# A gather of 128 table rows, split into 127 rows by GpSimd and one row by SyncE

## The chip, the cores and the metric

One core of one Trainium2 chip. The metric is the device time of one execution in microseconds (us); lower is better. The time before is the median of three runs.

## What is computed

A recommendation network over a batch of 2048 samples with 26 categorical features. Every sample's feature picks one row of 64 floats (256 bytes) from that feature's table of 12,500 rows; then a linear and a pairwise-product part feed a small network:

```python
emb = tables[arange(26)[None, :], inputs]          # 2048 x 26 x 64, fp32
lz = emb.reshape(B, 26 * 64) @ lin_w + lin_b       # 2048 x 256
delta = einsum('bfe,of->boe', emb, inner_w)        # 2048 x 256 x 64
lp = sqrt(sum(delta * delta, axis=-1))             # 2048 x 256
h = relu(concat([lz, lp], axis=1) @ w1 + b1)       # 2048 x 32
y = sigmoid(h @ w2 + b2)                           # 2048 x 1
```

All is fp32. The table rows that are picked amount to 2048 x 26 = 53,248 rows of 256 bytes, 13.6 MB.

## The kernel before, in words

**Tiles.** The 2048 samples are cut into 16 tiles of 128. A tile has 64 samples of each half of the batch (`h`). The 128 partitions of the gathered tile stand for two halves of the features (u = 0, 1: features 0 to 12 and 13 to 25) times 64 samples, so the gather for one place `(c, h)`, with c in 0 to 12, fetches 128 table rows, one per partition: 64 samples of feature c and 64 of feature 13 + c. A tile has 13 x 2 = 26 such places. The 13 columns c form four blocks (`BLOCKS`, line 47): 4, 4, 4 and 1, so 8, 8, 8 and 2 gathers.

**Row numbers.** VectorE turns raw indices into row numbers of the flattened table, `idx_row` (`rows_of`, lines 385 to 394), first for tile 0 alone, then for the other 15 tiles; each raises `rows_ready`.

**GpSimd (lines 182 to 207).** After building an identity matrix it does nothing but gather: for each tile, block, column and half one indirect DMA (line 204) from the table into `emb[s][:, c, h, :]`, where s = t % 2 (two slots). Its completion adds 16 to `gathered[s][k]`. From the third tile on it waits for `tile_turned`: TensorE must have transposed the tile that used the slot. In the tiles of `LENT` (4, 8 and 12) the last column's gathers go to a buffer of their own, `lent[i]`, and the one for h = 1 is left out (lines 201 to 203).

**SyncE (lines 159 to 180).** It loads indices and weights; then it stands in for these three gathers: for each lent tile and each of 128 partitions it loads the row number into a register (line 173, eight at a time, `AHEAD`) and issues a DMA of one table row of 256 bytes (line 176). These have no slot to wait for. At the end it waits for `sig_ready` and stores the output.

**TensorE (lines 209 to 319).** Preparation first: it folds lin_w and w1 into one matrix (lines 233 to 249). Then per tile, in an order written out by hand (lines 277 to 319): `turn(t, 0)`, `turn(t, 1)`, `linear(t, 0)`, `turn(t, 2)`, `linear(t, 1)`, `turn(t, 3)`, the products of feature pairs in four steps (`gram`, line 295), `linear(t, 2)`, `linear(t, 3)`, the weighted sums of pairs (line 307), the small network (lines 313 and 318). A `turn` (lines 251 to 262) waits for the block's gathers, for `gathered[s][k]` to reach `landed(t, k)`, in a lent tile for all 128 single rows as well, then for the copy that frees `turned`; it transposes each column and raises `tile_turned`.

**ScalarE and VectorE** copy what TensorE leaves in PSUM: the turned blocks in turn (line 324), the pair products (line 334), and the steps between the last matmuls (lines 376, 446, 452).

Of the kernel before, what the change touches and what calls it, by code (L numbers as in the profile page):

```python
# [5 lines left out]
def product_network_kernel(  # L6
# [25 lines left out]

    B, F = r_inputs.shape
    _, V, E = tables.shape
    O = inner_w.shape[0]
    HID = w1.shape[1]
    P = 128
    TILES = B // P
    HB = P // 2
    FH = F // 2  # L40
# [6 lines left out]
    BLOCKS = [range(c, min(c + CH, FH)) for c in range(0, FH, CH)]  # L47
# [2 lines left out]
    STEP_B = QUAD * GROUPS  # L50
    STEPS = HB // STEP_B
    GRAMS = 2
    LENT = (4, 8, 12)
    AHEAD = 8
    LENT_C, LENT_H = FH - 1, 1

    def landed(t, k):

        return sum(16 * (2 * len(BLOCKS[k]) - (k == len(BLOCKS) - 1 and v in LENT)) for v in range(t % BUF, t + 1, BUF))
    BUF = 2  # L60
    HALF_F = BANK // HID

    table_rows = tables.rearrange("f v e -> (f v) e")
# [5 lines left out]
    with ctx:  # L69
        def sb(name, shape, dt=fp32):  # L70
            return ctx.enter_context(nc.sbuf_tensor(name, shape, dt))

        def sem(name):
            return ctx.enter_context(nc.semaphore(name))
# [7 lines left out]
        idx_row = sb("idx_row", [P, TILES, 2, FH], u32)  # L82
        feat_no = sb("feat_no", [P, 2 * FH], i32)
        emb = [sb(f"emb{s}", [P, FH, 2, E]) for s in range(BUF)]
        lent = [sb(f"lent{i}", [P, 2, E]) for i in range(len(LENT))]
        xt = [sb(f"xt{s}", [P, HB, SLOTS]) for s in range(BUF)]
        pairs = [sb(f"pairs{s}", [P, Q, P]) for s in range(BUF)]
        square = sb("square", [P, OH, P])
# [3 lines left out]
        ident = sb("ident", [P, P])  # L92
# [40 lines left out]
        bias_done = sem("bias_done")  # L133
        bias_ready = sem("bias_ready")
        gathered = [[sem(f"gathered{s}_{k}") for k in range(len(BLOCKS))] for s in range(BUF)]
        lent_loaded = [sem(f"lent_loaded{i}") for i in range(len(LENT))]
        tile_turned = sem("tile_turned")
        xt_kept = [sem("xt_kept_act"), sem("xt_kept_dve")]
        gram_done = sem("gram_done")
# [10 lines left out]
        NB = len(BLOCKS)  # L150
# [4 lines left out]
        def load_indices(eng, fh, tiles, loaded):  # L155
            eng.dma_start(idx_raw[fh * HB:(fh + 1) * HB, tiles, :, :],
                          idx_dram[:, tiles, :, fh * FH:(fh + 1) * FH]).then_inc(loaded, 16)

        @block.sync
        def _(sp):  # L160
            load_indices(sp, 0, slice(0, 1), idx_loaded[0])
            sp.wait_ge(pads_zero, 1)
            sp.dma_start(inner_sb[:, :, 0:F], inner_w.rearrange("(p h) f -> p h f", h=OH)).then_inc(inner_loaded, 16)
            sp.dma_start(lin_sb[:, :, :], lin_dram).then_inc(lin_loaded, 16)
            for fh in range(2):
                for h in range(2):
                    sp.dma_start(idx_raw[fh * HB:(fh + 1) * HB, 1:, h, :],
                                 idx_dram[:, 1:, h, fh * FH:(fh + 1) * FH]).then_inc(idx_loaded[1], 16)

            sp.wait_ge(rows_ready, 2)  # L170
            for i, t in enumerate(LENT):
                for p0 in range(0, P, AHEAD):
                    rows = [sp.value_load(idx_row[p:p + 1, t, LENT_H, LENT_C:LENT_C + 1])
                            for p in range(p0, p0 + AHEAD)]
                    for p, row in enumerate(rows, p0):
                        sp.dma_start(lent[i][p:p + 1, LENT_H, :],
                                     table_rows[bass.ds(row, 1), :]).then_inc(lent_loaded[i], 16)
            sp.wait_ge(sig_ready, 1)
            sp.dma_start(out_dram, y_sig[:, :]).then_inc(out_stored, 16)
            sp.wait_ge(out_stored, 16)  # L180

        @block.gpsimd
        def _(pool):
            for fh in range(2):
                nc.gpsimd.iota(feat_no[fh * HB:(fh + 1) * HB, :].rearrange("p (h c) -> p h c", h=2),
                               [[0, 2], [1, FH]], base=fh * FH, channel_multiplier=0).then_inc(feat_ready, 1)
            pool.wait_ge(feat_ready, 2)
            nc.gpsimd.memset(ident[:, :], 0.0).then_inc(ident_zero, 1)
            pool.wait_ge(ident_zero, 1)
            nc.gpsimd.affine_select(out=ident[:, :], in_=ident[:, :], compare_op=ALU.not_equal, fill=1.0,  # L190
                                    base=0, pattern=[[-1, P]], channel_multiplier=1).then_inc(ident_ready, 1)
            for t in range(TILES):
                s = t % BUF
                if t < 2:
                    pool.wait_ge(rows_ready, t + 1)
                if t >= BUF:
                    pool.wait_ge(tile_turned, (t - BUF + 1) * NB)
                for k, chunks in enumerate(BLOCKS):
                    for c in chunks:
                        for h in range(2):  # L200
                            if t in LENT and (c, h) == (LENT_C, LENT_H):
                                continue
                            dst = lent[LENT.index(t)][:, h, :] if t in LENT and c == LENT_C else emb[s][:, c, h, :]
                            nc.gpsimd.indirect_dma_start(  # L204
                                dst, None, table_rows,
                                bass.IndirectOffsetOnAxis(ap=idx_row[:, t, h, c:c + 1], axis=0)
                            ).then_inc(gathered[s][k], 16)

        @block.tensor
        def _(pe):  # L210
# [39 lines left out]

            def turn(t, k):
                s, n = t % BUF, t * NB + k
                pe.wait_ge(gathered[s][k], landed(t, k))
                if t in LENT and LENT_C in BLOCKS[k]:
                    pe.wait_ge(lent_loaded[LENT.index(t)], P * 16)
                if n >= 1:
                    pe.wait_ge(xt_kept[(k - 1) % 2], (n - 1) // 2 + 1)
                for i, c in enumerate(BLOCKS[k]):
                    src = lent[LENT.index(t)] if t in LENT and c == LENT_C else emb[s][:, c, :, :]
                    last = nc.tensor.transpose(turned[:, i * P:(i + 1) * P],  # L260
                                               src[:, :, :].rearrange("p h e -> p (h e)"), ident[:, :])
                last.then_inc(tile_turned, 1)

            def linear(t, k):
# [12 lines left out]
            for t in range(TILES):  # L277
                s = t % BUF
                turn(t, 0)
                turn(t, 1)  # L280
                linear(t, 0)
                turn(t, 2)
                linear(t, 1)
                turn(t, 3)
                pe.wait_ge(xt_kept[1], (t + 1) * NB // 2)
                for step in range(STEPS):
# [4 lines left out]
                    for g in range(GROUPS):  # L291
                        b0 = step * STEP_B + g * QUAD
                        for h in range(2):
                            rows = slice(h * E, (h + 1) * E)
# [186 lines left out]
```

## Time and profile before

| | |
|---|---|
| median of 3 runs | 544.3 us (543.01 to 544.51) |
| the profiled execution | 542.46 us |
| its span | 540.7 us |
| TensorE's mean granted clock | 0.718 of full speed |
| GpSimd busy | 391.0 us (72%) |
| TensorE busy (matmul / weight load) | 358.4 / 311.2 us |
| VectorE, ScalarE busy | 178.5, 171.2 us |
| DMA | 20,840 packets, 16.36 MB, mean 30 GB/s |

An engine's busy time is the time in which its instructions ran. The profile also gives the chain that ended last, which is followed back from the last instruction by what released each; the groups of instructions by source line, with the idle time ahead of them and its releaser; the waits; and a timeline. "issue" is time in which an engine waited for nothing that the profile shows. SPq is SyncE's queue, where DMAs are issued; a DMA's row gives the time of issuing it, not of moving data. For a gather on GpSimd the row gives the time that GpSimd itself was at work.

### The profile page before, as it was taken

To read this page: it belongs to the slowest core of one execution; us is meant where nothing else is said; L and a number is where in the kernel's file an instruction comes from. 1 tells how busy PE (TensorE), PEld (TensorE's weight loads), DVE (VectorE), ACT (ScalarE), POOL (GpSimd) and SP (SyncE) were. 2 spreads that over 40 slices of the span, in tenths; PEclk is the share of its full clock that TensorE was granted. 3 is DMA by queue.
4 is the path that set the end of the run, shared out by engine and by line. 5 is a ranking of instruction groups with operands and counts; after the bars stand their busy time and mean duration, and the time that the engine had idled before them with its cause. 6 is when DMAs were issued, how large, how long until landed. Compare 5 with 4: busy or idle time off the path is not lost.

```text
span 540.7 us, 10740 instructions
## 1 busy us (share of the span) xinstructions
PE 358.4 (66%) x3654; PEld 311.2 (58%) x3654; DVE 178.5 (33%) x630; ACT 171.2 (32%) x580; POOL 391.0 (72%) x421
## 2 busy tenths in 40 slices
PE   1798777774746758397574958747396675629646
PEld 0597666663635648286463847646385564628535
DVE  3501516161612316151140614305061241605224
ACT  1201625151513305061241514215161341505124
POOL 6777777777777777777777777777777777777730
PEclk9999978785865756557685585768558675855878
DMA  8222222222221222222222222222212222121210
GB/s 164 26 29 27 29 28 28 29 28 28 28 27 29 28 29 27 28 28 29 27 29 28 27 26 28 28 27 29 27 27 27 28 28 26 28 27 29 28 15 2
DMA packets 20840, 16.36 MB, mean 30 GB/s; under 512 B 12514, under 2 KB 14178, under 8 KB 20786
## 3 DMA queue, kind: packets, MB, share of 16 engines
q0 software_dynamic: 13216, 13.56, 19.6%
q1 hardware_dynamic: 6912, 2.05, 1.9%
q8 instruction: 29, 0.48, 0.4%
q14 instruction: 25, 0.20, 0.1%
q10 hardware_dynamic: 658, 0.07, 0.1%
HBM read 15.64 MB, written 0.01 MB: 29 GB/s over the span
## 4 chain that ended last, share of the span: by engine, by line
POOL 71%; issue 23%; DVE 2%; PE 2%; DMA 1%; POOLq 0%; ACT 0%; DVEq 0%
POOL emb L204 71%; DVE pairs L334 1%; PE sums L307 1%; POOL lent L204 1%; DMA emb<-in_L_rec_tables_dram,idx_row 0%; DMA idx_raw<-in_r_inputs_dram 0%; PE head L269 0%; PE turned L260 0%; POOLq L69 0%; PE gram L295 0%; PE head L313 0%; DVE square L446 0%; ACT lp L376 0%; PE sums L318 0%; DVE xt L324 0%
## 5 line engine op out<-in xcount | busy, mean ns | idle before, releaser
L204 POOL DMA_INDIRECT emb<-in_L_rec_tables_dram,idx_row x410 | 387.2, 944 | 126.8 <-issue 124.7
L334 ACT COPY pairs<-gram 26x56 f32<-26x56 f32 (+1 forms) x512 | 122.7, 240 | 65.2 <-PE gram L295 58.2
L334 DVE COPY pairs<-gram 26x56 f32<-26x56 f32 (+1 forms) x512 | 127.7, 249 | 38.0 <-PE gram L295 29.8
L295 PE MATMUL gram<-xt 64*128 64x104 f32 x1024 | 102.5, 367 | 31.9 <-DVE pairs L334 24.0
L260 PE MATMUL turned<-ident,emb 128*128 128x128 f32 x205 | 52.3, 391 | 105.8 <-DMA emb<-in_L_rec_tables_dram,idx_row 90.6
L295 PEld LDWEIGHTS gram<-xt 64*128 64x128 f32 x1024 | 92.6, 269 | 42.2 <-ACT pairs L334 30.3
L269 PE MATMUL head<-xt,fold 64*32 64x64 f32 x1664 | 101.1, 287 | 0.0
L260 PEld LDWEIGHTS turned<-ident,emb 128*128 128x128 f32 x205 | 32.1, 191 | 115.9 <-DMA emb<-in_L_rec_tables_dram,idx_row 101.8
L269 PEld LDWEIGHTS head<-xt,fold 64*32 64x32 f32 x1664 | 89.3, 146 | 13.5 <-issue 13.5
L324 ACT COPY xt<-turned 128x512 f32<-128x512 f32 x32 | 32.7, 1021 | 189.2 <-PE turned L260 189.2
L324 DVE COPY xt<-turned 128x512 f32<-128x512 f32 (+1 forms) x32 | 22.2, 695 | 207.9 <-PE turned L260 207.9
L307 PE MATMUL sums<-pairs,ww 128*128 128x128 f32 x448 | 56.9, 287 | 3.1 <-DVE pairs L334 2.8
L307 PEld LDWEIGHTS sums<-pairs,ww 128*128 128x128 f32 x448 | 54.3, 201 | 6.4 <-ACT pairs L334 6.4
L376 ACT ACTIVATE lp<-square 128x256 f32<-128x256 f32 x16 | 6.7, 416 | 69.8 <-DVE square L446 69.8
L446 DVE TENSOR_SCALAR square<-sums 128x256 f32<-128x256 f32 x16 | 6.8, 424 | 59.8 <-PE sums L307 59.8
L246 PEld LDWEIGHTS head<-w_sb,linT 128*128 128x128 f32 x104 | 22.3, 333 | 0.0
L246 PE MATMUL head<-w_sb,linT 128*128 128x32 f32 x104 | 22.2, 400 | 0.0
L313 PE MATMUL head<-lp,w_sb 128*32 128x64 f32 x128 | 10.1, 222 | 15.4 <-ACT lp L376 15.4
L313 PEld LDWEIGHTS head<-lp,w_sb 128*32 128x32 f32 x128 | 7.6, 109 | 18.5 <-ACT lp L376 18.5
L452 DVE TENSOR_SCALAR hid<-head,hid_bias 32x64 f32<-32x64 f32 x32 | 7.4, 267 | 18.8 <-PE head L313 18.8
L318 PE MATMUL sums<-w_sb,hid 33*128 33x1 f32 x32 | 6.1, 257 | 8.9 <-DVE hid L452 8.9
L318 PEld LDWEIGHTS sums<-w_sb,hid 33*128 33x128 f32 x32 | 4.7, 184 | 11.5 <-DVE hid L452 11.5
(39 smaller groups left out, 50.1 us busy)
## 6 DMA issues: line engine op xcount, KB each, us to landing
emb<-in_L_rec_tables_dram,idx_row POOLq DMA_INDIRECT x410
lent<-in_L_rec_tables_dram SPq DMA_DIRECT2D x384, 0.2 KB
lin_sb<-in_L_rec_lin_w_dram SPq DMA_DIRECT2D x1, 1664.0 KB, 8.8
idx_raw<-in_r_inputs_dram SPq DMA_DIRECT2D x4, 48.8 KB, 7.3
w_sb<-in_L_rec_w_dram ACTq DMA_DIRECT2D x1, 64.0 KB
lent<-in_L_rec_tables_dram,idx_row POOLq DMA_INDIRECT x3
inner_sb<-in_L_rec_inner_w_dram SPq DMA_DIRECT2D x1, 26.0 KB, 2.6
idx_raw<-in_r_inputs_dram SPq DMA_DIRECT2D x1, 6.5 KB, 2.1
```

The lines of the kernel that those rows point to most:

```text
L204: nc.gpsimd.indirect_dma_start(dst, None, table_rows, bass.IndirectOffsetOnAxis(ap=idx_row[:, t, h, c:c + 1], axis=0)).then_inc(gathered[s ...
L246: last = nc.tensor.matmul(head[bk][:, col * HID:(col + 1) * HID], linT[:, f, oh, :, :].rearrange("p r e -> p (r e)"), w1_sb[:, oh, :], sta ...
L260: last = nc.tensor.transpose(turned[:, i * P:(i + 1) * P], src[:, :, :].rearrange("p h e -> p (h e)"), ident[:, :])
L269: nc.tensor.matmul(head[h][0:HID, 0:HB], fold[rows, f, :], xt[s][rows, :, f], start=(f == 0), stop=False)
L295: last = nc.tensor.matmul(gram[n % GRAMS][:, h, g * K:(g + 1) * K], xt[s][rows, b0:b0 + QUAD, :].rearrange("p b f -> p (b f)"), xt[s][rows ...
L307: last = nc.tensor.matmul(sums[:, oh * P:(oh + 1) * P], ww[:, q, oh, :], pairs[s][:, q, :], start=(q == 0), stop=(q == Q - 1))
L313: last = nc.tensor.matmul(head[h][0:HID, 0:HB], w1_sb[:, OH + oh, :], lp[:, oh, h * HB:(h + 1) * HB], start=False, stop=(oh == OH - 1))
L318: nc.tensor.matmul(sums[:, y_col + t:y_col + t + 1], hid[:, :], w2_sb[:, :], start=True, stop=True).then_inc(y_done, 1)
L324: return copy(dst, turned[:, 0:len(chunks) * P].rearrange("p (c u b) -> p c u b", u=2, b=HB))
L334: last = copy(dst[:, :, first:first + STEP_B - j:QUAD, :], src[j * SLOTS:j * SLOTS + F, :, :, j, l * Q:l * Q + nf])
L446: nc.vector.tensor_scalar(square[:, :, :].rearrange("p h b -> p (h b)"), sums[:, 0:OH * P], 0.0, None, ALU.max).then_inc(square_kept, 1)
L452: last = nc.vector.tensor_scalar(hid[0:HID, h * HB:(h + 1) * HB], head[h][0:HID, 0:HB], hid_bias[:, :], 0.0, ALU.add, ALU.max)
```

## The change

From the second tile on (`FIRST_ALONE = 1`) each of GpSimd's gathers takes partitions 0 to 126 (`ALONE = 127`), and the row of partition 127 is fetched by SyncE, one DMA of 256 bytes per place: 26 for each of 15 tiles, 390 in all. SyncE now writes into the slot `emb[s]` that GpSimd fills as well, so from the third tile on it waits for `tile_turned` as GpSimd does; its row numbers are loaded a block at a time (8, 8, 8, 2). A `turn` waits for the gathers of its block and for the block's single rows, which have semaphores of their own, `alone_loaded[s][k]`. The lent tiles go, with their buffers, semaphores and the function `landed`: all 16 tiles have their 26 gathers on GpSimd, 416 where there were 413. The first tile's gathers still take 128 rows.

```diff
--- before.py
+++ after.py
@@ -50,14 +50,16 @@
     STEP_B = QUAD * GROUPS
     STEPS = HB // STEP_B
     GRAMS = 2
-    LENT = (4, 8, 12)
-    AHEAD = 8
-    LENT_C, LENT_H = FH - 1, 1
-
-    def landed(t, k):
-
-        return sum(16 * (2 * len(BLOCKS[k]) - (k == len(BLOCKS) - 1 and v in LENT)) for v in range(t % BUF, t + 1, BUF))
     BUF = 2
+    FIRST_ALONE = 1
+    ALONE = P - 1
+
+    def rounds(t):
+
+        return t // BUF + 1
+
+    def alone_rounds(t):
+        return len([v for v in range(t % BUF, t + 1, BUF) if v >= FIRST_ALONE])
     HALF_F = BANK // HID
 
     table_rows = tables.rearrange("f v e -> (f v) e")
@@ -82,7 +84,6 @@
         idx_row = sb("idx_row", [P, TILES, 2, FH], u32)
         feat_no = sb("feat_no", [P, 2 * FH], i32)
         emb = [sb(f"emb{s}", [P, FH, 2, E]) for s in range(BUF)]
-        lent = [sb(f"lent{i}", [P, 2, E]) for i in range(len(LENT))]
         xt = [sb(f"xt{s}", [P, HB, SLOTS]) for s in range(BUF)]
         pairs = [sb(f"pairs{s}", [P, Q, P]) for s in range(BUF)]
         square = sb("square", [P, OH, P])
@@ -133,7 +134,7 @@
         bias_done = sem("bias_done")
         bias_ready = sem("bias_ready")
         gathered = [[sem(f"gathered{s}_{k}") for k in range(len(BLOCKS))] for s in range(BUF)]
-        lent_loaded = [sem(f"lent_loaded{i}") for i in range(len(LENT))]
+        alone_loaded = [[sem(f"alone_loaded{s}_{k}") for k in range(len(BLOCKS))] for s in range(BUF)]
         tile_turned = sem("tile_turned")
         xt_kept = [sem("xt_kept_act"), sem("xt_kept_dve")]
         gram_done = sem("gram_done")
@@ -168,13 +169,16 @@
                                  idx_dram[:, 1:, h, fh * FH:(fh + 1) * FH]).then_inc(idx_loaded[1], 16)
 
             sp.wait_ge(rows_ready, 2)
-            for i, t in enumerate(LENT):
-                for p0 in range(0, P, AHEAD):
-                    rows = [sp.value_load(idx_row[p:p + 1, t, LENT_H, LENT_C:LENT_C + 1])
-                            for p in range(p0, p0 + AHEAD)]
-                    for p, row in enumerate(rows, p0):
-                        sp.dma_start(lent[i][p:p + 1, LENT_H, :],
-                                     table_rows[bass.ds(row, 1), :]).then_inc(lent_loaded[i], 16)
+            for t in range(FIRST_ALONE, TILES):
+                s = t % BUF
+                if t >= BUF:
+                    sp.wait_ge(tile_turned, (t - BUF + 1) * NB)
+                for k, chunks in enumerate(BLOCKS):
+                    places = [(c, h) for c in chunks for h in range(2)]
+                    rows = [sp.value_load(idx_row[ALONE:P, t, h, c:c + 1]) for c, h in places]
+                    for (c, h), row in zip(places, rows):
+                        sp.dma_start(emb[s][ALONE:P, c, h, :],
+                                     table_rows[bass.ds(row, 1), :]).then_inc(alone_loaded[s][k], 16)
             sp.wait_ge(sig_ready, 1)
             sp.dma_start(out_dram, y_sig[:, :]).then_inc(out_stored, 16)
             sp.wait_ge(out_stored, 16)
@@ -198,12 +202,10 @@
                 for k, chunks in enumerate(BLOCKS):
                     for c in chunks:
                         for h in range(2):
-                            if t in LENT and (c, h) == (LENT_C, LENT_H):
-                                continue
-                            dst = lent[LENT.index(t)][:, h, :] if t in LENT and c == LENT_C else emb[s][:, c, h, :]
+                            rows = P if t < FIRST_ALONE else ALONE
                             nc.gpsimd.indirect_dma_start(
-                                dst, None, table_rows,
-                                bass.IndirectOffsetOnAxis(ap=idx_row[:, t, h, c:c + 1], axis=0)
+                                emb[s][0:rows, c, h, :], None, table_rows,
+                                bass.IndirectOffsetOnAxis(ap=idx_row[0:rows, t, h, c:c + 1], axis=0)
                             ).then_inc(gathered[s][k], 16)
 
         @block.tensor
@@ -250,15 +252,14 @@
 
             def turn(t, k):
                 s, n = t % BUF, t * NB + k
-                pe.wait_ge(gathered[s][k], landed(t, k))
-                if t in LENT and LENT_C in BLOCKS[k]:
-                    pe.wait_ge(lent_loaded[LENT.index(t)], P * 16)
+                pe.wait_ge(gathered[s][k], rounds(t) * 2 * len(BLOCKS[k]) * 16)
+                if t >= FIRST_ALONE:
+                    pe.wait_ge(alone_loaded[s][k], alone_rounds(t) * 2 * len(BLOCKS[k]) * 16)
                 if n >= 1:
                     pe.wait_ge(xt_kept[(k - 1) % 2], (n - 1) // 2 + 1)
                 for i, c in enumerate(BLOCKS[k]):
-                    src = lent[LENT.index(t)] if t in LENT and c == LENT_C else emb[s][:, c, :, :]
                     last = nc.tensor.transpose(turned[:, i * P:(i + 1) * P],
-                                               src[:, :, :].rearrange("p h e -> p (h e)"), ident[:, :])
+                                               emb[s][:, c, :, :].rearrange("p h e -> p (h e)"), ident[:, :])
                 last.then_inc(tile_turned, 1)
 
             def linear(t, k):
```

## Rows read from the trace of the kernel before

**Rows 1.** The page: busy time of each engine; the chain that ended last, by engine and line
```profile
PE 358.4 (66%) x3654; PEld 311.2 (58%) x3654; DVE 178.5 (33%) x630; ACT 171.2 (32%) x580; POOL 391.0 (72%) x421
...
POOL 71%; issue 23%; DVE 2%; PE 2%; DMA 1%; POOLq 0%; ACT 0%; DVEq 0%
POOL emb L204 71%; DVE pairs L334 1%; PE sums L307 1%; POOL lent L204 1%; DMA emb<-in_L_rec_tables_dram,idx_row 0%; DMA idx_raw<-in_r_inputs_dram 0%; PE head L269 0%; PE turned L260 0%; POOLq L69 0%; PE gram L295 0%; PE head L313 0%; DVE square L446 0%; ACT lp L376 0%; PE sums L318 0%; DVE xt L324 0%
```

**Rows 2.** The page, costliest groups: busy, mean ns | idle before, releaser
```profile
L204 POOL DMA_INDIRECT emb<-in_L_rec_tables_dram,idx_row x410 | 387.2, 944 | 126.8 <-issue 124.7
...
L260 PE MATMUL turned<-ident,emb 128*128 128x128 f32 x205 | 52.3, 391 | 105.8 <-DMA emb<-in_L_rec_tables_dram,idx_row 90.6
```

**Rows 3.** The instructions of line 204, ns min/median/max; then GpSimd's waits
```profile
L204 POOL DMA_INDIRECT emb<-in_L_rec_tables_dram,idx_row x410: 940/944/1165, 4.1 to 518.7; - x137
L204 POOL DMA_INDIRECT lent<-in_L_rec_tables_dram,idx_row x3: 940/944/944, 164.2 to 421.4; - x3
...
  issue: 125.6, 412
...
POOL emb L204 <- issue: 124.7, 409, 0.3
POOL emb L204 <- DVE idx_row L393: 2.1, 1, 2.1
```

**Rows 4.** GpSimd's timeline: the first gather, the 27th, and the last (413th)
```profile
4.07 1.11 POOL L204 DMA_INDIRECT emb<-in_L_rec_tables_dram,idx_row  x1 [2.13 <-DVE idx_row L393]
...
36.90 0.94 POOL L204 DMA_INDIRECT emb<-in_L_rec_tables_dram,idx_row  x1 [0.30 <-issue]
...
518.73 0.95 POOL L204 DMA_INDIRECT emb<-in_L_rec_tables_dram,idx_row  x1 [0.30 <-issue]
```

**Rows 5.** The page: DMA queues, and the issues of gathers and single rows
```profile
q0 software_dynamic: 13216, 13.56, 19.6%
q1 hardware_dynamic: 6912, 2.05, 1.9%
...
emb<-in_L_rec_tables_dram,idx_row POOLq DMA_INDIRECT x410
lent<-in_L_rec_tables_dram SPq DMA_DIRECT2D x384, 0.2 KB
```

**Rows 6.** Timeline of the tail, all engines (the last tile)
```profile
516.23 0.94 POOL L204 DMA_INDIRECT emb<-in_L_rec_tables_dram,idx_row  x1 [0.30 <-issue]
...
518.92 1.12 PE L260 MATMUL turned<-ident,emb 128*128 128x128 f32 x4 [6.72 <-DMA emb<-in_L_rec_tables_dram,idx_row]
...
519.97 1.96 PE L269 MATMUL head<-xt,fold 64*32 64x64 f32 x32
...
521.85 0.48 PE L260 MATMUL turned<-ident,emb 128*128 128x128 f32 x1
...
522.79 2.04 PE L295 MATMUL gram<-xt 64*128 64x104 f32 x32 [0.46 <-DVE xt L324]
...
538.82 0.38 SPq L179 DMA_DIRECT2D out_dram<-y_sig  x1
```

**Rows 7.** SyncE's single rows: instructions of lines 173 and 176, ns
```profile
L173 SPq TENSOR_LOAD <-idx_row x384: 260/273/582, 15.2 to 302.2; - x192
...
L176 SPq FUSED_REGOPS  x384: 37/37/51, 17.7 to 305.4; - x192
L176 SPq MOVE lent<-in_L_rec_tables_dram x384: 29/29/42, 17.8 to 305.5; - x192
L176 SPq DMA_DIRECT2D lent<-in_L_rec_tables_dram x384: 224/225/323, 17.9 to 305.6; - x192
```

**Rows 8.** Timeline: the fourth turn of tile 7, and GpSimd's 233rd gather
```profile
264.98 0.48 PE L260 MATMUL turned<-ident,emb 128*128 128x128 f32 x1
...
294.06 0.94 POOL L204 DMA_INDIRECT emb<-in_L_rec_tables_dram,idx_row  x1 [0.30 <-issue]
```

**Rows 9.** TensorE's timeline: the first tile, and the first turn of the second
```profile
49.62 1.08 PE L260 MATMUL turned<-ident,emb 128*128 128x128 f32 x4 [0.74 <-ACT fold L362]
51.90 1.09 PE L260 MATMUL turned<-ident,emb 128*128 128x128 f32 x4 [1.20 <-ACT xt L324]
...
57.75 0.48 PE L260 MATMUL turned<-ident,emb 128*128 128x128 f32 x1
...
74.29 0.66 PE L260 MATMUL turned<-ident,emb 128*128 128x128 f32 x4
```

## The prediction

> **What bounds the kernel now.** I read the chain that ended last first. It gives 71% of the span to GpSimd's gathers and 23% to "issue" [rows 1]: nearly the whole span is one engine issuing one kind of instruction. The costliest groups say which: 410 gathers into emb at 944 ns, with 124.7 us of idle time before them that nothing released but their own issue, and three more into lent [rows 2, 3]. The durations of line 204 (940 to 944 ns, one at 1165) and the waits say that GpSimd never stood waiting for a buffer: its only wait for another engine is 2.1 us at the start [rows 3]. TensorE, by contrast, waits 90.6 us for gathered data [rows 2]. So the time now is a start, a metronome of gathers and a tail.
>
> The metronome: the 27th gather (the first of the second tile) starts at 36.90 us, the 413th and last at 518.73 [rows 4]. That is 386 periods in 481.83 us, 1.2483 us each: 0.944 busy, 0.304 between. The profiled execution took 542.5 us; its span is 540.7, and 1.8 lie around it. The median of the runs shown is 544.3, 1.8 higher; I work out differences in the profiled execution and add them to the median. A measurement of this kernel can tell about 0.3% (1.6 us) from no change.
>
> **The formula.** With g the new period of a 127-row gather and d what the tail grows by: the first tile keeps its 128-row gathers, so 36.90 stands; 15 tiles of 26 gathers follow, so the last starts 389 periods later where it was 386. Time = 544.3 + (389 g - 481.8) + d = 62.5 + 389 g + d.
>
> **Part by part.**
>
> *Three gathers come back.* Before, tiles 4, 8 and 12 each left one gather to SyncE; now all 416 are on GpSimd. Three more at 1.2483: **+3.7 us**, all on the path, as nothing else sets the rhythm [rows 1, 3].
>
> *One row less in 390 gathers.* The trace has no gather of another size. If the price were wholly per row, a row would be 944/128 = 7.4 ns, and 389 of them 2.9 us; if it were wholly fixed, nothing. All 413 have one size, so neither end has a nearer row, and I take the middle, **-1.4 us** (bounds -2.9 and 0). The 0.304 us between gathers I leave as it is. A price that changes by more than a row's share is what the two first rivals are about.
>
> *How the rows land.* The software queue moved 13,216 packets in 413 gathers, 32 each, and used 19.6% of 16 engines' span [rows 5]: 0.196 x 16 x 540.7 / 413 = 4.1 us of engine time for one gather, and 0.26 us of it on each engine if the work lies evenly. Should 127 rows not be spread, a gather lands up to 4.1 - 0.3 = 3.8 us later. Throughput would stand it: 4.1 us of one engine per 1.25 us needs a little over 3 of 16 engines, if successive gathers take different ones. In the middle of the kernel it costs nothing: it is hidden by the 7 us in which TensorE waits anyway each tile [rows 2, 6], and a slot is filled again only a tile (32 us) later. In the tail it shows. The last full block's last gather starts at 516.23 and TensorE turns it at 518.92; the last gather starts at 518.73, and its turn at 521.85 follows TensorE's own linear work closely [rows 6]. Both would move by the 3.8 us, and all behind them (16.8 us to the store at 538.82) with them. So d is between 0 and 3.8; I take the middle, **+1.9 us**.
>
> The Trainium skill (DMA: Bandwidth & Descriptors, Why a DMA increments its semaphore by 16 and not by 1) says that the number of engines is the largest one up to 16 that divides the outer dimension, which makes 127 partitions go to one engine, though it knows direct copies from GpSimd where 127 are spread. By it d would be the 3.8 rather than 0. No row here shows a count that 16 does not divide.
>
> *SyncE's rows.* 384 single rows go, 390 come: 26 for each of 15 tiles, with the same instructions: a load of the index (273 ns), two register operations, the DMA (225 ns) [rows 7]. From 15.2 to 305.8 us 384 of them took 0.757 us each, so a tile costs 26 x 0.757 = 19.7 us, against GpSimd's 32.4. SyncE now waits for the slot as GpSimd does. In a middle tile the fourth turn ends at 265.5 [rows 8]; SyncE is then done with the tile two further on at 285.2, while GpSimd only begins it at 294.1 (its 233rd gather: 9 tiles less two lent ones) [rows 8]. The first one: turns of tile 0 end at 58.2 [rows 9], GpSimd starts tile 2 at 36.9 + 26 x 1.248 = 69.4, SyncE has its first block's 8 rows out by 64.3 and all by 77.9, and TensorE asks for the first block no earlier than 79. Tile 1's rows start at 15.2 at once. Cost 0, covered by 9 us at the thinnest; without that cover up to 19.7 - 9 us a tile would be at stake. Behind SyncE's waits only its own rows and the output store are queued, and the last rows are out some 9 us before GpSimd begins the last tile, so the store isn't held up.
>
> *DMA traffic.* SyncE's queue, 1.9% of the engines now [rows 5], keeps about its number of rows. Cost 0, beside engines that are four fifths free.
>
> *TensorE's waits.* 60 waits more on its queue, in an engine that idles 90.6 us for data [rows 2]. Only the last tile's could count, and its semaphores are long full. Cost 0. The lent tiles and their separate source go: nothing.
>
> **Sum**: 544.3 + 3.7 - 1.4 + 1.9 = **548.5 us**, its own range 544.3 + 0.8 = 545.1 to 544.3 + 7.5 = 551.8.
>
> **The rivals.**
>
> 1. *The gather becomes cheaper by more than a row, so faster.* Place: GpSimd's own work per gather. Each of 413 gathers made 32 packets [rows 5], evenly dealt over 16 engines if the layout of 128 rows is what it looks like; if a good part of the 944 ns and of the 304 ns behind it is spent per DMA engine served, a gather that serves one engine sheds it. Against: no row separates that share. It decides from 389 g below 481.8 - d, so from 9.7 ns less per gather (d = 0) or 19.5 ns (d = 3.8): a small threshold, which is why this gets much weight. Its lower end is TensorE. Tile 0, whose data had all landed, took it from 49.62 to 74.29, 24.7 us, with no wait for data [rows 9]; 49.6 + 16 x 24.7 + 2 for output is 447, and about 450 on the scale of the median. The floor is reached at g = 0.99; the middle between there and break-even is g = 1.11, which gives 62.5 + 431.8 + 3.8 = **498 us**. Chance 0.42, of it 0.02 too small to measure.
>
> 2. *The gather becomes dearer.* Same place: addresses that are now written for 16 engines side by side (8 rows each) would be written one after the other for one, or GpSimd would wait until that engine has room. Bounds: nothing, and 4.1 us per gather, the engine time of an entire gather (about 1650 us). A quarter more on the busy part, my choice near the low end because the gathers of this trace hold so closely to 944 [rows 3], is g = 1.48: 62.5 + 577 + 3.8 = **643 us**. Chance 0.20, half of it below 600 us (g = 1.37).
>
> 3. *Only the landing differs*: price as forecast, all rows of a gather through one engine, 544.3 + 3.7 - 1.4 + 3.8 = **550.4 us**. Chance 0.20, within the forecast's own case, whose 0.36 holds both placements (the other, rows spread as now, 546.6). This is the one that the rule above speaks for, and no trace row contradicts it.
>
> 4. *SyncE is late.* If its rows took longer than now and the slot's wait chained with them, tiles would go at SyncE's pace. It needs over 32.4 us a tile where I find 19.7; at, say, 36 us a tile it would be 544.3 + 15 x 3.6 = **598 us**. Chance 0.02.
>
> That the change doesn't do what it says, that 127 rows are treated just as 128, is the 546.6 above.
>
> **Chances and range.** Forecast's case 0.36 (0.06 of it within 1.6 us: if price and tail both fall near their low ends), rival 1 0.42, rival 2 0.20, rival 4 0.02. Faster 0.40; same 0.06 + 0.02 = 0.08; slower 0.30 + 0.20 + 0.02 = 0.52. The likeliest single result is the forecast, though cases of both signs hold most of the chance; its own range is 545.1 to 551.8. The range for 8 in 10 has to reach into both first rivals: down to 460, leaving out the tenth in which TensorE is nearly the bound, and up to 600, leaving out the dear half of rival 2.
>
> **What would show it.** In the profile after: 416 gathers on line 204 (26 with 128 partitions, 390 with 127). Their median duration decides: 937 to 944 ns is the forecast, 927 or less rival 1, over 960 rival 2; the idle time before them, 0.30 us each, can decide as well. The number of software packets tells the placement: 32 per gather if as now, other sizes and a different number if one engine serves. The time from the last gather's start to the last turn, now 3.1 us, would be near 6.9 if it does. SyncE's DMAs should run to about 480 us, one tile ahead, with waits for turned; TensorE should wait for emb by the software queue and never by a SyncE row. If GpSimd waits for turned, TensorE has become the bound, and rival 1 holds at its floor. The forecast is wrong if the gather's period leaves 1.24 to 1.25 us.

## The result: 1324.7 us, 2.4 times the time before

The change takes 1324.7 us (median of 4 runs, 1323.8 to 1325.7) against 544.1 us, a ratio of 2.435 with a 95% interval of 2.431 to 2.439. The forecast was 548.5 us, with a range of 460 to 600. It was wrong.

**The page of the kernel after** (busy line, DMA queue, chain, the two groups that answer to [rows 1, 2, 5]):

```profile
PE 386.3 (29%) x3654; PEld 333.8 (25%) x3654; DVE 178.8 (14%) x630; ACT 171.5 (13%) x580; POOL 1016.5 (77%) x424
...
q0 software_dynamic: 56992, 16.53, 28.2%
...
POOL 76%; issue 21%; PE 1%; DMA 1%; DVE 0%; POOLq 0%; ACT 0%; DVEq 0%
...
L206 POOL DMA_INDIRECT emb<-in_L_rec_tables_dram,idx_row x416 | 1015.5, 2441 | 282.2 <-issue 279.9
L261 PE MATMUL turned<-ident,emb 128*128 128x128 f32 x208 | 60.2, 432 | 872.1 <-DMA emb<-in_L_rec_tables_dram,idx_row 870.2
```

The same two entries hold the chain as before, GpSimd and its issue, but the gather's mean went from 944 to 2441 ns and the idle time before gathers from 127 to 282 us. TensorE waits 870 us for data where it waited 91. The software queue moved 56,992 packets instead of 13,216, and 16.53 MB instead of 13.56, though it fetched 6 table rows fewer. The first tile's 26 gathers have 32 packets each, as before, which leaves 144 for each of the other 390.

**GpSimd's timeline after**, around the border of the first and the second tile [rows 4]:

```profile
35.69 0.94 POOL L206 DMA_INDIRECT emb<-in_L_rec_tables_dram,idx_row  x1 [0.30 <-issue]
36.94 2.55 POOL L206 DMA_INDIRECT emb<-in_L_rec_tables_dram,idx_row  x1 [0.30 <-issue]
39.79 2.55 POOL L206 DMA_INDIRECT emb<-in_L_rec_tables_dram,idx_row  x1 [0.31 <-issue]
...
54.02 2.55 POOL L206 DMA_INDIRECT emb<-in_L_rec_tables_dram,idx_row  x1 [0.31 <-issue]
61.41 2.54 POOL L206 DMA_INDIRECT emb<-in_L_rec_tables_dram,idx_row  x1 [4.84 <-issue]
```

Two things are to be seen. The first 127-row gather takes 2.55 us where the last 128-row one took 0.94. And the eighth starts 4.84 us after the end of the seventh, where 0.30 is the rule. Such long pauses come 45 times, three a tile, ahead of places 7, 15 and 23 (counted from 0), with a median of 3.67 us and a sum of 167 us. The profile calls them "issue", as nothing it shows released them.

**The sum of the difference**, from these rows. Up to the start of the last gather: 389 gathers x (2.541 - 0.944) = 621 us; pauses 167 - 45 x 0.305 = 153 us; three gathers more, 3.7 us. From there to the last turn it takes 5.5 us where it took 3.1, so 2.4 us more. Together 780 us, against 780.6 between the medians. The profiled executions lie 782.5 us apart, as the work behind the last turn took 1.8 us longer in the one after (more on this in experiment 9).

### The profile page after: what moved, and what is told of

Its sections match the earlier page's. It is cut to its first block, busy times and chain, and to the rows that moved or that the text cites. A ratio compares the mean times of both kernels' runs of the same rounds, so it can differ in the third digit from the quotient of the medians.

```text
span 1323.2 us, 10767 instructions
## 1 busy us (share of the span) xinstructions
PE 386.3 (29%) x3654; PEld 333.8 (25%) x3654; DVE 178.8 (14%) x630; ACT 171.5 (13%) x580; POOL 1016.5 (77%) x424
## 3 DMA queue, kind: packets, MB, share of 16 engines
q0 software_dynamic: 56992, 16.53, 28.2%
## 4 chain that ended last, share of the span: by engine, by line
POOL 76%; issue 21%; PE 1%; DMA 1%; DVE 0%; POOLq 0%; ACT 0%; DVEq 0%
POOL emb L206 76%; PE gram L296 0%; DMA emb<-in_L_rec_tables_dram,idx_row 0%; PE sums L308 0%; POOLq L71 0%; DMA idx_raw<-in_r_inputs_dram 0%; PE head L270 0%; DVE pairs L335 0%; PE head L314 0%; PE turned L261 0%; DVE square L447 0%; ACT lp L377 0%; PE sums L319 0%; DVE xt L325 0%; DVE hid L453 0%
## 5 line engine op out<-in xcount | busy, mean ns | idle before, releaser
L206 POOL DMA_INDIRECT emb<-in_L_rec_tables_dram,idx_row x416 | 1015.5, 2441 | 282.2 <-issue 279.9
L261 PE MATMUL turned<-ident,emb 128*128 128x128 f32 x208 | 60.2, 432 | 872.1 <-DMA emb<-in_L_rec_tables_dram,idx_row 870.2
L261 PEld LDWEIGHTS turned<-ident,emb 128*128 128x128 f32 x208 | 36.9, 212 | 887.3 <-DMA emb<-in_L_rec_tables_dram,idx_row 884.5
L325 ACT COPY xt<-turned 128x512 f32<-128x512 f32 x32 | 32.6, 1020 | 921.0 <-PE turned L261 921.0
L296 PE MATMUL gram<-xt 64*128 64x104 f32 x1024 | 119.9, 413 | 21.6 <-DVE pairs L335 13.1
L296 PEld LDWEIGHTS gram<-xt 64*128 64x128 f32 x1024 | 109.0, 313 | 32.9 <-ACT pairs L335 21.1
L270 PEld LDWEIGHTS head<-xt,fold 64*32 64x32 f32 x1664 | 89.2, 145 | 13.4 <-issue 13.3
```

The lines of the kernel that those rows point to most:

```text
L206: nc.gpsimd.indirect_dma_start(emb[s][0:rows, c, h, :], None, table_rows, bass.IndirectOffsetOnAxis(ap=idx_row[0:rows, t, h, c:c + 1], axis=0)
L261: last = nc.tensor.transpose(turned[:, i * P:(i + 1) * P], emb[s][:, c, :, :].rearrange("p h e -> p (h e)"), ident[:, :])
L270: nc.tensor.matmul(head[h][0:HID, 0:HB], fold[rows, f, :], xt[s][rows, :, f], start=(f == 0), stop=False)
L296: last = nc.tensor.matmul(gram[n % GRAMS][:, h, g * K:(g + 1) * K], xt[s][rows, b0:b0 + QUAD, :].rearrange("p b f -> p (b f)"), xt[s][rows ...
L325: return copy(dst, turned[:, 0:len(chunks) * P].rearrange("p (c u b) -> p c u b", u=2, b=HB))
```

## The experiments

Experiments 2 and 9 give the median of several runs of the kernel; the others are single runs, and what is read from them is far above the 0.3% by which runs of one kernel differ.

### 1. The 127-row gather by itself

```diff
-    FIRST_ALONE = 1
+    FIRST_ALONE = 2
...
-                for k, chunks in enumerate(BLOCKS):
-                    places = [(c, h) for c in chunks for h in range(2)]
...
-                        sp.dma_start(emb[s][ALONE:P, c, h, :],
...
-                if t >= FIRST_ALONE:
-                    pe.wait_ge(alone_loaded[s][k], alone_rounds(t) * 2 * len(BLOCKS[k]) * 16)
```

> 127-row gathers without SyncE's single rows and TensorE's waits for them, from the third tile on (tiles 0 and 1 whole; partition 127 keeps old rows, so the output is not the reference's). Theory A, the price is in the gather itself: 14 x 26 = 364 gathers at 2.54 us busy, the long pauses as after the change, 1324.7 - 25 x (3.24 - 1.25) = 1275 us. Theory B, SyncE's rows or the added waits hold GpSimd up: 944 ns, no pauses, about 548 us.

Measured: 1272.0 us, 127-row gathers at 2.54 us, 42 pauses at the same places. The last 128-row gather, the first 127-row one and the first pause:

```profile
68.15 0.94 POOL L196 DMA_INDIRECT emb<-in_L_rec_tables_dram,idx_row  x1 [0.30 <-issue]
69.40 2.56 POOL L196 DMA_INDIRECT emb<-in_L_rec_tables_dram,idx_row  x1 [0.30 <-issue]
...
92.66 2.54 POOL L196 DMA_INDIRECT emb<-in_L_rec_tables_dram,idx_row  x1 [3.63 <-issue]
```

The price is in the gather; SyncE's rows have no part in it.

### 2. SyncE's rows by themselves

```diff
-                            rows = P if t < FIRST_ALONE else ALONE
+                            rows = P
...
-                        sp.dma_start(emb[s][ALONE:P, c, h, :],
+                        sp.dma_start(spare[s][ALONE:P, c, h, :],
```

> All 416 gathers with 128 rows; SyncE's 390 single rows in step with the tiles as in the change, but into a spare buffer, and TensorE waits for them as in the change. Theory A: only the three gathers that came back show, 544.1 + 3.7 = 547.9 us (546.9 to 548.9), gathers at 944 ns. Theory B (SyncE's rows cost something of their own): above 549 us, with waits of TensorE or GpSimd for them.

Measured (median of 6 runs): 548.1 us against 543.8, ratio 1.0079 (1.006 to 1.0098), so +4.3 us, or 3.3 to 5.3 by the interval, where 3.7 were expected. The groups and the last gather of this run:

```profile
L207 POOL DMA_INDIRECT emb<-in_L_rec_tables_dram,idx_row x416 | 392.9, 945 | 128.6 <-issue 126.2
```

```profile
522.56 0.94 POOL L207 DMA_INDIRECT emb<-in_L_rec_tables_dram,idx_row  x1 [0.30 <-issue]
```

The last gather starts at 522.56, 3.8 us after 518.73 [rows 4]: three periods. The 390 single rows and the waits for them cost nothing that can be told.

### 3. Thirteen sizes in one kernel

```diff
-    ALONE = P - 1
+    ROWS = (128, 128, 126, 125, 124, 122, 120, 112, 96, 64, 127, 113, 121, 119, 32, 128)
...
-                            rows = P if t < FIRST_ALONE else ALONE
+                            rows = ROWS[t]
```

> No single rows; the gathers of tiles 0 to 15 take 128, 128, 126, 125, 124, 122, 120, 112, 96, 64, 127, 113, 121, 119, 32, 128 rows (the rest keep old rows; output not the reference's). Theory A, the price follows the rows per DMA engine r, where the engines in use are the largest divisor of the row count up to 16: busy = 837 + 13.4 r ns through the two known points (r = 8: 944, r = 127: 2541). So 126 (r 9) 958; 125 (25) 1172; 124 (31) 1253; 122 (61) 1655; 120 (8) 944; 112 (7) 931; 96 (6) 917; 64 (4) 891; 127 2541; 113 (113) 2353; 121 (11) 984; 119 (17) 1065; 32 (2) 864 ns; the whole about 669 us. Theory C, every count but the full 128 is written row by row at 20 ns a row: 126 2520, 120 2400, 64 1280, 32 640 ns; the whole about 957 us. Long pauses: in the tile of 127 rows in any case; in that of 113 rows if they follow the number of gathers, not if they follow the number of entries (8 x 114 = 912).

Measured: 682.0 us. The table by stage, one row for each tile from the third (126 rows) to the fifteenth (32 rows), of line 196's gathers alone: window, length, GpSimd's busy time (number), granted clock, DMA share, GB/s:

```profile
69.30:102.70 33.40, 25.46 (x26) 0.80 0.18 27
102.70:141.60 38.90, 30.99 (x26) 0.68 0.14 23
141.60:182.80 41.20, 33.33 (x26) 0.71 0.14 22
182.80:233.90 51.10, 43.11 (x26) 0.63 0.22 19
233.90:267.20 33.30, 25.45 (x26) 0.60 0.18 25
267.20:299.30 32.10, 24.07 (x26) 0.66 0.17 25
299.30:330.90 31.60, 23.70 (x26) 0.66 0.13 21
330.90:362.20 31.30, 23.43 (x26) 0.61 0.09 15
362.20:446.30 84.10, 66.06 (x26) 0.54 0.28 13
446.30:524.50 78.20, 61.21 (x26) 0.54 0.27 13
524.50:558.60 34.10, 26.12 (x26) 0.65 0.18 25
558.60:594.70 36.10, 28.20 (x26) 0.59 0.16 23
594.70:625.10 30.40, 22.45 (x26) 0.67 0.05 9
```

The busy time divided by 26 is that of one gather. In the table below "engines" is the largest divisor of the row count up to 16:

| rows | engines | rows per engine | expected ns | measured ns |
|---|---|---|---|---|
| 126 | 14 | 9 | 958 | 979 |
| 125 | 5 | 25 | 1172 | 1192 |
| 124 | 4 | 31 | 1253 | 1282 |
| 122 | 2 | 61 | 1655 | 1658 |
| 120 | 15 | 8 | 944 | 979 |
| 112 | 16 | 7 | 931 | 926 |
| 96 | 16 | 6 | 917 | 912 |
| 64 | 16 | 4 | 891 | 901 |
| 127 | 1 | 127 | 2541 | 2541 |
| 113 | 1 | 113 | 2353 | 2354 |
| 121 | 11 | 11 | 984 | 1005 |
| 119 | 7 | 17 | 1065 | 1085 |
| 32 | 16 | 2 | 864 | 863 |

Theory A stands, theory C (a price by rows) falls: 113 rows cost 2354 ns and 119 cost 1085. Most of the sizes that leave some engines out lie 20 to 35 ns above the line, so 120 rows cost more than 128. The whole came out 13 us above the 669 expected. About 4 us of it lie in these sizes, and 9 us in the pauses of the 113-row tile (places 8, 16, 24; 3.2 to 3.5 us each), which I had left open. The Trainium skill's rule (DMA: Bandwidth & Descriptors, Why a DMA increments its semaphore by 16 and not by 1) gives the same engine counts. The trace agrees: the records name no engine, but the 126-row gathers made 14 packets of nine rows (2,304 bytes) each, and the 125-row gathers five of 16 rows and five of nine.

### 4. Prime counts

```diff
+    ROWS = (128, 128, 127, 127, 113, 109, 107, 101, 97, 89, 79, 67, 53, 37, 19, 128)
```

> No single rows; the tiles' gathers take 128, 128, 127, 127, 113, 109, 107, 101, 97, 89, 79, 67, 53, 37, 19, 128 rows, prime numbers from the third tile on but for the last (the rest keep old rows; output not the reference's). Theory A, the law holds for counts it was not drawn from: busy = 837 + 13.4 r ns with r the whole count: 109: 2300, 101: 2192, 89: 2031, 79: 1897, 67: 1736, 53: 1548, 37: 1334, 19: 1092 ns, each within 30; with the pauses of the two sizes known the whole is about 934 us, 20 to 60 more if smaller ones pause too. Theory C, a fixed penalty for a single engine (say 1,500 ns) with a small price per row: 19 rows stay above 2,000 ns.

Measured: 937.9 us. The table by stage for the tiles of 109, 101, 89, 79, 67, 53, 37 and 19 rows:

```profile
315.90:385.10 69.20, 59.80 (x26) 0.55 0.28 13
...
453.80:518.70 64.90, 57.02 (x26) 0.55 0.28 13
...
582.30:643.10 60.80, 52.87 (x26) 0.56 0.26 13
643.10:700.40 57.30, 49.40 (x26) 0.62 0.25 12
700.40:753.60 53.20, 45.23 (x26) 0.60 0.23 11
753.60:801.80 48.20, 40.34 (x26) 0.57 0.22 10
801.80:844.50 42.70, 34.79 (x26) 0.58 0.11 8
844.50:881.00 36.50, 28.56 (x26) 0.59 0.07 6
```

That is 2300, 2193, 2033, 1900, 1740, 1552, 1338 and 1098 ns, within 7 ns of the line, which was drawn from two points before. Theory C falls: 19 rows would have stayed above 2,000 ns. So GpSimd's price is 837 ns plus 13.4 ns for each row of the fullest engine.

### 5. The pauses: two semaphores, in turn

```diff
-            ).then_inc(gathered[s][k], 16)
+            ).then_inc(gathered[s][k][h], 16)
```

> The change with the gathers of each block counted on two semaphores, one for each half of the batch, where it had one. The 45 long pauses after the change come ahead of the eighth gather of each 8-gather block. Theory P, the limit is by semaphore: with 4 gathers on each no pause is left, 1324.7 - 45 x 3.4 = 1171 us. Theory R, a common store of addresses is full after some 1,000 entries whatever the semaphore: pauses stay, about 1325 us. Busy time of a gather 2.54 us under both.

Measured: 1196.4 us; the pauses are neither gone nor as they were. GpSimd's timeline at place 7 of the second tile:

```profile
51.14 2.54 POOL L206 DMA_INDIRECT emb<-in_L_rec_tables_dram,idx_row  x1 [0.30 <-issue]
53.98 2.55 POOL L206 DMA_INDIRECT emb<-in_L_rec_tables_dram,idx_row  x1 [0.30 <-issue]
57.48 2.54 POOL L206 DMA_INDIRECT emb<-in_L_rec_tables_dram,idx_row  x1 [0.94 <-issue]
```

0.94 us where it was 4.84; over all 45 pauses the median is 0.80 us where it was 3.67. In the packets' times the paused gather starts 0.97 us (median) after the landing of the gather just before it when a block has one semaphore, and 0.96 us after the landing of the one before that when it has two. So the pause looks like a wait for a gather to land, and which gather it is depends on the semaphores. Both theories as worded missed.

### 6. Four semaphores

```diff
+            ).then_inc(gathered[s][k][(2 * (c - chunks[0]) + h) % 4], 16)
```

> The change with four semaphores for each 8-gather block, two gathers on each (two for the last block). With two semaphores the pauses shrank from 3.67 to 0.80 us, and the paused gather started 0.96 us after the landing of the gather before the last, the last one on its own semaphore. Theory P, the pause is a wait for the earlier gathers on the paused gather's own semaphore: the last one on it is now four back and long landed, so the gap is the common 0.30 us, and the whole 1324.7 - 45 x 3.4 = 1172 us. Theory R, it waits for the gather before the last whatever the semaphore: 0.8 us stay, about 1196 us. Busy time 2.54 us under both.

Measured: 1171.0 us, and no pause. GpSimd's waits (total, times, longest):

```profile
POOL emb L206 <- issue: 126.6, 415, 0.3
```

### 7. A wait more often

```diff
+                        if t >= FIRST_ALONE and c % 2 == 0:
+                            pool.wait_ge(rows_ready, 2)
```

> The change, with a wait that is long fulfilled (rows_ready) put on GpSimd's queue ahead of every fourth gather. The pauses after the change come at places 7, 15 and 23 of each tile, so the count begins anew at the tile's first gather, the one that carries a wait. Theory W, a waiting instruction frees what has landed: no pause, about 1172 us. Theory N, the wait is not what starts the count anew: the 45 pauses stay, about 1325 us.

Measured: 1323.5 us, with 45 pauses at the same places (median 3.66 us). Theory W falls. GpSimd's waits:

```profile
POOL emb L208 <- issue: 277.9, 415, 4.2
```

### 8. Two semaphores, one for each half of a block

The prime sizes had given more places to fit: pauses at 8, 16, 24 with 113 rows (3.5 to 3.6 us), at 9, 17, 25 with 109 and 107 rows (0.8 to 0.9 us), none with 101 rows or fewer. From them came the reading that is in the expectation.

```diff
+            ).then_inc(gathered[s][k][(c - chunks[0]) // 2], 16)
```

> The change with two semaphores for each 8-gather block as in the run with two, but the first four gathers of a block on one and the last four on the other, where they took turns. A reading that fits the pauses so far: just over 1,000 entries per engine are kept (127 rows and one more each: seven gathers fit); when the next doesn't fit, GpSimd waits until all that was issued on the least recently used semaphore has landed. Theory L (that reading): at place 7 this is the first half, last issued at place 3 and long landed, so no pause, 1172 us. Theory P (it waits for its own semaphore): the gather just before it is on it, pauses of 3.7 us, 1325 us. Busy time 2.54 us under both.

Measured: 1172.7 us, no pause. GpSimd's waits:

```profile
POOL emb L206 <- issue: 126.4, 415, 0.3
```

Two semaphores in turn leave 0.8 us, two by halves leave nothing. Theory L stands, as the only one of those tried that fits these kernels. It also accounts for the shorter pauses of the prime sizes. With 109 rows nine gathers of 110 entries fit and the tenth (place 9) doesn't; the least recently used semaphore is then that of the block before, whose last gather was issued two places earlier, so little is left to wait for. By this reading the room is 1,020 to 1,023 entries: ten gathers of 102 fit, eight of 128 don't. Worked through gather by gather, it puts 197 of the 198 pauses of all these kernels at their places. The one it misses is in experiment 3, where a pause at place 7 should have come at 6, behind tiles of smaller gathers. It remains a reading of places and lengths: the account itself stands in no trace.

### 9. More of what the kernel before did

```diff
-    LENT = (4, 8, 12)
+    LENT = (3, 6, 9, 12, 15)
```

> The kernel before with five lent gathers, in tiles 3, 6, 9, 12 and 15, where it had three (SyncE's 640 rows take 640 x 0.757 = 485 us and end near 500 us, before the fourth block of the last tile is due). Theory A, GpSimd's periods are the time: two fewer, 543.8 - 2 x 1.248 = 541.3 us (540.3 to 542.3). Theory S, SyncE's rows come too late in the last tile or earlier: no gain, 543.8 us or above, with TensorE waiting for lent.

Measured (median of 12 runs): 542.8 us against 544.0, ratio 0.998 (0.9971 to 0.999): 1.2 us faster than the kernel before, by half of what was expected. TensorE never waited for lent. What the expectation had wrong is the tail, as the rows of the last tile show:

```profile
515.13 0.94 POOL L204 DMA_INDIRECT emb<-in_L_rec_tables_dram,idx_row  x1 [0.30 <-issue]
516.38 0.94 POOL L204 DMA_INDIRECT lent<-in_L_rec_tables_dram,idx_row  x1 [0.30 <-issue]
...
518.08 1.12 PE L260 MATMUL turned<-ident,emb 128*128 128x128 f32 x4 [7.15 <-DMA emb<-in_L_rec_tables_dram,idx_row]
```

The tail begins when the last full block has landed, with its last gather at 515.13 here and 516.23 in the kernel before [rows 6]. The fifth gather left out is tile 15's last one, behind that point, so only one period (1.248 us) is saved ahead of it, and the medians are 1.2 us apart. That no more than one period could show follows from the order of the gathers; no run had the fifth lent gather in an earlier tile.

The two profiled executions hide this. The one of the kernel before took 542.46 us, 1.5 less than its median here, and the one of this kernel 543.23. The stage of the last 19 us, of the kernel before and of this one (length, then busy times of PE, PEld, DVE, ACT, POOL, granted clock, DMA share, GB/s):

```profile
521.70:540.70 19.00, 11.91 (x148) 10.34 (x143) 9.26 (x36) 9.56 (x35) 0.00 (x0) 0.86 0.01 1
```

```profile
522.40:541.40 19.00, 14.69 (x142) 13.44 (x140) 8.86 (x35) 9.55 (x35) 0.00 (x0) 0.68 0.01 1
```

TensorE's granted clock was 0.86 of full speed on average in the one profile and 0.68 in the other. From 521.7 to 526.0 us, where the pair products begin, it was 0.93 in the first, so mostly the upper level (2.4 GHz), and 0.50 in the second, the lower one (1.2 GHz). In the 13.8 us before the last full block's turn TensorE was busy for 4.6 us in both. Its first 32 pair products took 2.04 us [rows 6] and this:

```profile
521.95 3.75 PE L295 MATMUL gram<-xt 64*128 64x104 f32 x32 [0.46 <-DVE xt L324]
```

From the last turn to the output store it is 18.6 us, against 17.0 before. The profiles of experiment 2 and of the kernel after show 0.68 in their last 19 us too. Why the clock came out lower in these tails was not tried. That the usual execution of the kernel before has such a tail as well, and its profiled one not, would fit its median, but no profile shows it.

## Why the prediction was wrong, point by point

- **What bounds the kernel and the formula: right.** GpSimd's period times the number of gathers was the time, before and after. With the measured mean period, (1297.07 - 36.94) / 389 = 3.239 us, the formula gives 62.5 + 1260.1 = 1322.6 us plus the tail, against 1324.7.
- **Three gathers come back, +3.7: right** (experiment 2).
- **One row less in 390 gathers, -1.4 with bounds -2.9 and 0: the step that failed.** It is +1.597 us each, +621 us in the formula's 389. The price doesn't go by the rows of the gather, of which one is gone: it goes by the rows of the fullest engine, and these went from 8 to 127 (experiments 3, 4). The two ends, wholly per row and wholly fixed, bound the price only as long as the rows stay spread over the engines; the forecast weighed one engine for the landing alone and left its price to rival 2.
- **"The 0.304 us between gathers I leave as it is": wrong as well**, +153 us of pauses (experiments 5 to 8). No rival had them, though rival 2's second half, waiting until the engine has room, is close to it.
- **Rival 2** had the place, and a mechanism that the runs fit, addresses written one after the other for one engine; the period stayed under its upper bound (3.24 of 4.1 us). Its size was a choice near the low end, a quarter more, where 2.7 times was measured, and of its chance of 0.20 the range took in only the half below 600 us. The choice was argued from how closely the gathers hold to 944 ns, which says nothing of another size. The rows had more: 32 packets a gather on 16 engines is two each, one of them 8 rows; one engine alone means 16 times as many in line.
- **Rival 1** (cheaper) had the chance 0.42 on the thought that each engine served has a price. It is the other way round: 16 engines with two rows each cost 863 ns, one engine with 19 rows 1098.
- **How the rows land:** on one engine, as rival 3 had it. The Trainium skill's rule (DMA: Bandwidth & Descriptors, Why a DMA increments its semaphore by 16 and not by 1) had named this, and the packets agree: seven of 16 rows and one of 15 for each gather. The tail grew by 2.4 us up to the last turn, within the 0 to 3.8 forecast, but this is luck in part. The landing comes 2.7 us after the end of a gather where it came 1.5 after, so 1.2 us later and not 3.8; and the gather itself is 1.6 us longer, which the forecast didn't have. The last gather starts at 1297.07 and the last turn comes 5.5 us later, where it was 3.1:

```profile
1297.07 2.54 POOL L206 DMA_INDIRECT emb<-in_L_rec_tables_dram,idx_row  x1 [0.30 <-issue]
...
1302.58 0.48 PE L261 MATMUL turned<-ident,emb 128*128 128x128 f32 x1 [2.48 <-DMA emb<-in_L_rec_tables_dram,idx_row]
```

- **SyncE's rows, cost 0: right.** Rival 4 didn't occur. SyncE spent its time waiting for TensorE's turns:

```profile
SPq L178 <- PE turned L261: 767.3, 14, 60.2
```

## What to carry to other kernels

A gather issued by GpSimd whose row count has no large divisor up to 16 isn't a slightly smaller version of one that has: before taking a row off, factor the new count, and take the price from the rows of the fullest engine. A size that no trace shows needs its own measurement of one instruction, and until there is one the range must reach the upper bound that was worked out, not a comfortable fraction of it. Where gathers put long lists on one engine, spread their completions over semaphores so that the one used longest ago has landed early: here it was worth 152 us of 1324.7.

## What the runs showed of the hardware

- A 127-row gather has 144 packets: seven of 4,096 bytes (16 rows) and one of 3,840 (15 rows); for each of these eight, 15 small ones, 105 of 64 bytes and 15 of 60 in all, which is 4 bytes for each row, 15 times over; and 16 of 4 bytes. The records name no engine. I read them as one engine with the rows, 15 others with a list of the same length, and one completion from each of the 16. The small packets make the 3 MB that the queue moved more. That GpSimd's 13.4 ns a row are spent on writing these lists, side by side, is my inference; the packets and the line of experiments 3 and 4 are measured.
- Spread over 16 engines rows are nearly free: 32 rows cost 863 ns and 128 cost 944.
- The eight large packets of a 127-row gather follow one another and take 1.8 us (median), not the 4.1 that the sum of the spread gathers' packet times gave.
